# Two sandwich layers on eight cores: the last token tile finished and stored in quarters

## The edit

Tile 15 is taken out of the two loops of halves. It is cut into quarters of 1024 columns. Quarters 0 to 2 are scaled by ScalarE and added to by VectorE; quarter 3 is scaled and added to by GpSimd alone, after the same statistics. All four stores are issued by SP, in the order 0, 3, 1, 2, on a semaphore of their own, and SP waits for them. Seven semaphores that nothing used are dropped from the list, and two are new.

```diff
+        def last_part(q):
+            return slice(q * 1024, (q + 1) * 1024), f_o(30 + q // 2)[:, (q % 2) * 1024:(q % 2 + 1) * 1024]
...
 @blk.sync
+            for q in (0, 3, 1, 2):
+                if q == 3:
+                    s.wait_ge(sem["fog"], 1)
+                else:
+                    s.wait_ge(sem["fo"], 30 + q + 1)
+                cols, room = last_part(q)
+                s.dma_start(out_d[15 * 128:16 * 128, cols], room).then_inc(sem["stE"], 16)
+            s.wait_ge(sem["stE"], 64)
...
 @blk.vector
-                for h in range(2):
-                    add_residual(8 + i, h)
+                if i < 7:
+                    for h in range(2):
+                        add_residual(8 + i, h)
+            v.wait_ge(sem["ldG3"], 64)
+            for q in range(3):
+                cols, room = last_part(q)
+                v.wait_ge(sem["yt"], 30 + q + 1)
+                v.tensor_tensor(room, room, f_x(15)[:, cols], op=OP.add).then_inc(sem["fo"], 1)
...
 @blk.scalar
-            for i in range(8):
+            for i in range(7):
                 scale_y(8 + i, 0)
                 scale_y(8 + i, 1)
+            a.wait_ge(sem["ystat"], 16)
+            for q in range(3):
+                cols, room = last_part(q)
+                if q % 2 == 0:
+                    a.wait_ge(sem["stO%d" % ((30 + q // 2) % 3)], 160)
+                a.activation(room, f_y(15)[:, cols], AF.Identity, bias=NM[:, 15:16], scale=RS[:, 15:16]
+                             ).then_inc(sem["yt"], 1)
...
 @blk.gpsimd
-            for i in range(8):
+            for i in range(7):
                 store_out(8 + i)
...
+            cols, room = last_part(3)
+            g.wait_ge(sem["ldG3"], 64)
+            g.wait_ge(sem["stO1"], 160)
+            g.wait_ge(sem["ystat"], 16)
+            edge(g.tensor_scalar(room, f_y(15)[:, cols], RS[:, 15:16], NM[:, 15:16], OP.mult, OP.add))
+            g.tensor_tensor(room, room, f_x(15)[:, cols], op=OP.add).then_inc(sem["fog"], 1)
             for k in range(3):
-                g.wait_ge(sem["stO%d" % k], 16 * len(range(k, 32, 3)))
+                g.wait_ge(sem["stO%d" % k], 16 * len(range(k, 30, 3)))
```

More of the change, by code:

```diff
@@ L152 @@
          "tr", "tev", "mm", "blk", "ev1", "ev2", "bns", "self", "xp", "x1stat", "x1norm",
-         "ystat", "yt", "fo", "pool"]
-        + ["ldS%d" % i for i in range(STAGES)] + ["ldP%d" % i for i in range(STAGES)]
+         "ystat", "yt", "fo", "pool", "fog", "stE"]
+        + ["ldS%d" % i for i in range(STAGES)] + ["ldP%d" % i for i in (0, 1, 5, 6)]
         + ["ldX%d" % i for i in range(16)] + ["ldH%d" % i for i in range(16)] + ["ldR%d" % i for i in range(NRING)]
```

## The computation

```python
def _layernorm(x, axis=-1, eps=1e-5):
    m = jnp.mean(x, axis=axis, keepdims=True)
    v = jnp.var(x, axis=axis, keepdims=True)
    return (x - m) / jnp.sqrt(v + eps)

# x: (2, 8192, 4096) f32, weights (4096, 4096), mask: a pattern of 32 x 32 blocks
x = x + _layernorm(einsum('bsk,nk->bsn', _layernorm(x), weight1 * blockmask))
x = x + _layernorm(einsum('bsi,oi->bso', _layernorm(x), sign(weight2)) + bias)
```

## Where the time went without the edit

| what | value |
|---|---|
| median of 3 runs | 1934.36 us (1932.96 to 1937.94) |
| the profiled execution, its own time | 1937.42 us |
| its span, slowest core (core 4) | 1935.4 us |
| spans of the 8 cores | 1923.1 to 1935.4 us |
| TensorE busy | 1843.5 us, 95% |
| VectorE busy | 973.8 us, 50% |
| ScalarE busy | 484.1 us, 25% |
| GpSimd busy | 220.0 us, 11% |
| mean granted clock of TensorE | 0.980 to 0.988 of full |

### Profiler output for the unedited kernel

How to read it: one execution, slowest core, us unless ns; L and a number is a source line. 1 busy time by engine, 2 the same in 40 slices (tenths; PEclk the granted TensorE clock), 3 DMA queues, 4 the chain that set the end, 5 groups by cost and what they waited for, 6 DMA issues and landing times.

```text
span 1935.4 us, 25514 instructions; the slowest of 8 cores (1923.1 to 1935.4 us)
## 1 busy us (share of the span) xinstructions
PE 1843.5 (95%) x9128; PEld 873.1 (45%) x9216; DVE 973.8 (50%) x1452; ACT 484.1 (25%) x449; POOL 220.0 (11%) x417
## 2 busy tenths in 40 slices
PE   2699999999999999999999999999999999999996
PEld 2445444444444444444444444444444444444442
DVE  6777587966554421566432544533452333332465
ACT  4526100000000000034453534433420110110032
POOL 4224100000011110111000000000001001000110
PEclk7799999999999999999999999999999999999998
DMA  9998799989898853977799999999955566662393
GB/s 301 317 306 260 217 317 314 320 270 282 247 308 254 239 181 111 280 236 219 224 283 282 291 264 284 285 299 280 279 196 144 183 211 201 196 201 71 134 299 160
DMA packets 121693, 471.49 MB, mean 244 GB/s; under 512 B 13520, under 2 KB 13520, under 8 KB 106208
## 3 DMA queue, kind: packets, MB, share of 16 engines
q1 hardware_dynamic: 85248, 289.44, 50.1%
q0 software_dynamic: 36320, 180.40, 28.4%
HBM read 354.45 MB, written 115.34 MB: 243 GB/s over the span
## 4 chain that ended last, share of the span: by engine, by line
PE 85%; DMA 6%; ACT 3%; DVE 3%; issue 2%; POOL 1%; DVEq 0%; SPq 0%; ACTq 0%; POOLq 0%
PE pb L464 83%; DMA ST<-w2s 3%; PE pb L451 2%; ACT HT L777 1%; DVE BNX L631 1%; DMA HT<-x 1%; ACT HT L824 1%; DMA x1d<-HT 1%; DMA HT<-y1d 0%; DMA ST<-x 0%; DVE HT L692 0%; ACT RING L793 0%; DVE BNX L695 0%; DMA y1d<-YS 0%; DVE HT L687 0%
## 5 line engine op out<-in xcount | busy, mean ns | idle before, releaser
L464 PE MATMUL pb<-RING,HT 128*128 128x512 bf16 (+1 forms) x8104 | 1768.6, 379 | 7.8 <-ACT HT L777 3.0
L464 PEld LDWEIGHTS pb<-RING,HT 128*128 128x128 bf16 x8192 | 800.8, 98 | 965.3 <-issue 7.3
L647 DVE BATCH_NORM_STATS2 BNST<-YS 128x6 f32<-128x512 bf16 x240 | 151.1, 680 | 181.7 <-ACT YS L787 181.5
L709 DVE TENSOR_TENSOR YS<-pb,BIA 128x512 bf16<-128x512 f32 x112 | 77.1, 691 | 328.0 <-PE pb L464 327.7
L787 ACT ACTIVATE YS<-pb 128x512 bf16<-128x512 f32 x128 | 74.5, 599 | 572.8 <-PE pb L464 571.7
L622 DVE TENSOR_TENSOR RING<-ST,ME 128x1024 bf16<-128x1024 f32 x122 | 146.2, 1222 | 117.4 <-PE pb L464 62.0
L793 ACT ACTIVATE RING<-ST 128x1024 fp8e4<-128x1024 f32 x128 | 132.1, 1068 | 208.0 <-DMA ST<-w2s 207.2
L601 DVE TENSOR_REDUCE MR<-ST 128x1 f32<-128x1024 int32 x123 | 147.4, 1215 | 44.7 <-DMA ST<-mask 42.5
L816 ACT ACTIVATE ST<-HT,NM,RS 128x2048 f32<-128x2048 bf16 x32 | 65.7, 2088 | 382.7 <-DVE NM L594 378.2
L777 ACT ACTIVATE HT<-pb 128x1024 bf16<-128x1024 bf16 x128 | 121.9, 1042 | 80.6 <-PE pb L451 80.6
L451 PE MATMUL pb<-IDN,HT 128*128 128x128 bf16 x960 | 76.7, 249 | 64.9 <-ACT HT L824 53.8
(11 more groups left out here) (41 smaller groups left out, 292.1 us busy)
## 6 DMA issues: line engine op xcount, KB each, us to landing
ST<-w2s SPq DMA_DIRECT2D x128, 512.0 KB, 13.9
ST<-mask SPq DMA_DIRECT2D x123, 512.0 KB, 10.4
ST<-w1s SPq DMA_DIRECT2D x122, 512.0 KB, 13.7
ST<-x POOLq DMA_DIRECT2D x64, 512.0 KB, 12.9
out<-ST POOLq DMA_DIRECT2D x32, 1024.0 KB, 7.8
HT<-x SPq DMA_DIRECT2D x28, 1024.0 KB, 24.9
y1d<-YS POOLq DMA_DIRECT2D x32, 512.0 KB, 7.6
c1d<-RING POOLq DMA_DIRECT2D x32, 512.0 KB, 10.4
```

What stands on the lines that cost most here:

```text
L464: ins = t.matmul(bank(b), HT[:, c:c + 128], w[:, e * 512:(e + 1) * 512], start=(first and e == 0), stop=(last and e == 3))
L647: v.bn_stats(BNST[:, c:c + 6], YS[:, i * 512:(i + 1) * 512]).then_inc(sem["bns"], 1)
L709: v.tensor_tensor(YS[:, i * 512:(i + 1) * 512], bank(i), BIA[:, (slab % 2) * 512:(slab % 2) * 512 + 512], op=OP.add).then_inc(sem["ev2"], 1)
```

## Forecast, written ahead of the run

TensorE was taken to bound all but the last twenty microseconds, a chain of statistics, scale, add and store. Issuing the last store 2.5 us earlier gave 1934.4 - 2.5 = 1931.9 us (0.13%), range 1928.8 to 1935.6 us.

## Timing with the edit

New time over old: 0.9976, so close to no change.

The kernel after takes 1931.11 us, the one before 1934.92 us in the same comparison (medians of 15 runs each). The ratio is 0.9976, with a 95% interval of 0.9967 to 0.9986, that is 4.6 us less (2.7 to 6.4 us). Both sets hold some disturbed runs of 2100 us and more; the ratios here leave them out, the medians do not.

A forecast was written before the change was run, and what follows sets the result against it.

The forecast's parts named there:

- its one term: Tail behind the last matmul: the last store is issued about 2.5 us earlier, the whole saving counted in the sum.
- the 7.3 us from the last issue to the end of the span: End of the kernel before, to 1935.4 us: start of the transfer, bytes and completion; no separate saving in the sum.
- some time more: Behind the last issue: half the store size should save this, four issues instead of two cost some; no size given.
- The step that failed: Tile 15's additions: VectorE adds three quarters in 3.4 us instead of 4.5, ending near 1925.4, if GpSimd keeps up.
- VectorE's start: First addition of tile 15: with quarters it can begin after half a ScalarE operation, about 1.0 us earlier.
- a limit on a part of the gain: Last stores: the bytes limit part of the earlier last issue, 2 MB at 442 GB/s taking 4.7 us.
- and has a gap behind it: First store of tile 15: it starts some 2.7 us earlier than now, with a gap following it.
- the estimate of 1.2 to 2 us for its addition: GpSimd's quarter 3: about 1.05 us scaling plus this addition, ready at about 1923.2 to 1924.0 us, before or near quarter 1.
- The way to the other side: Tail: GpSimd and VectorE stretch, quarter 3 delays 1 and 2, SP's stores land slower; 1935.9 us; slower by over 0.3%: 0.03.

## Afterwards

### Why the prediction was right, and where it was not

The time that was forecast, 2.5 us less and within 0.3%, came out with 4.6 us less (interval 2.7 to 6.4 us), and the direction was right. But the path that was summed up is not the one that brought it: its one term, 2.5 us for an earlier issue of the last store, came to 0.5 us, and what it left without a number, the stretch from that issue to the end of the span, shrank by 3.5 us (7.3 to 3.8 on the slowest cores). That the sum lay near the outcome is luck.

**The main cause** is that the stores of the last tile are issued and awaited by SP and not by GpSimd. With that alone, the tile still in halves, the tail (the time from the end of the last tile's statistics to the end of the core's span, as a median of the eight cores) went from 14.8 to 11.4 us, that is 3.4 us less, where the whole change made it 3.9 us shorter. The time went to 0.9981 of the kernel before (0.9969 to 0.9993); the whole change gave 0.9976 (0.9967 to 0.9986). The two intervals overlap; it is the tails that tell the sizes. And with the tile in four quarters, all scaled by ScalarE and added to by VectorE, putting issue and wait back on GpSimd made the tail 3.6 us longer (9.7 to 13.3).

Two things make up the 3.4 us. The bytes start 0.8 us earlier: SP begins to issue 0.08 us behind the addition, GpSimd 0.55, and SP's issue is shorter too, 0.34 against 0.53 us. And behind the last byte 0.8 us pass until the span ends instead of 3.3. Moving only the issue or only the wait to SP brought 1.2 and 1.3 us; both were needed for the whole. The prediction named the 7.3 us from the last issue to the end of the span (start of the transfer, bytes, completion) and expected "some time more" from the half-sized last store, but had no term for the end behind the last byte getting shorter, though 3.3 us without a byte stood there in the trace before.

The Trainium skill, in "Advanced Engine Details and Errata", section "DGE: Hardware vs Software", gives a latency to the first byte of about 1 us for descriptors made by GpSimd and of about 600 ns for those made by hardware. The direction agrees: from the start of the first issue to the first byte it was some 1.1 us before (1925.90 to about 1927.0) and 0.8 us after (1921.23 to about 1922.0).

**The step that failed** is "the last addition ends near 1925.4 instead of 1927.6", that is 2.2 us earlier, with the last store issued about 2.5 us earlier behind it. The last addition ended 6.91 us behind the statistics in both kernels, and the last issue moved from 7.47 to 6.98 us, all of it SP's quicker answer. VectorE's start was indeed 0.9 us earlier (1.49 against 2.42 us behind the statistics), but GpSimd's addition for its quarter and VectorE's second one did not run side by side. GpSimd's stands in the trace from 1919.96, when VectorE's first addition was running until about 1921.16; VectorE's second, from 1921.07, ended at 1924.21, 1.07 us after GpSimd's end at 1923.14. It took 3.14 us where the others took 1.21 to 1.23. GpSimd's took 3.18 us, about 2.0 of it behind the end of VectorE's first. Without GpSimd's addition (its scaling kept) all three took 1.22 us and the last ended 1.9 us earlier, so it is the addition that does it and not the scaling, ScalarE or the stores. GpSimd therefore took about 2.0 us of VectorE's time to spare it 1.2. With the fourth quarter on ScalarE and VectorE too, four additions took 4.63 us against 5.42 for three, and the tail was 9.7 us against 10.9.

By the Trainium skill, "SBUF — State Buffer", section "SBUF: two separate sides", VectorE and GpSimd share one pair of ports by an exclusive lock for the whole instruction, which a VectorE operation with two SBUF inputs takes against a GpSimd operation that reads SBUF: the loser blocks. The trace agrees to the order and the lengths above.

**The bytes** were treated as a limit on a part of the gain. Once they run they are the limit: 2.1 MB at about 410 GB/s are 5.1 us (the prediction took 442 GB/s and 4.7 us from a stretch of 2 us), and in the kernel before they ran without a gap, from 6.4 to 11.5 us behind the statistics. As long as the DMA engines always have a store at hand, the time of the last issue is worth nothing and that of the first byte everything. With GpSimd's addition left out the last addition came at 4.99 us instead of the 6.12 us of four additions on VectorE, and the tail was 9.7 us with both. The prediction had the first store 2.7 us earlier "and has a gap behind it", and that was right: 2.8 us earlier, 0.8 of them by SP (6.4 to 5.6 us with halves) and 2.0 by the smaller first piece (5.6 to 3.6 us), with a hole of some 0.6 us. The hole is there because no second quarter was ready early enough: the first store's bytes were through at about 1923.35, GpSimd's quarter was ready at 1923.14 and its bytes came 0.8 us later, at 1923.9, and VectorE's second was ready only at 1924.21, held up by GpSimd's addition. GpSimd's quarter was thus ready 4.7 us behind the statistics, not 2.6 to 3.4 as estimated: the estimate of 1.2 to 2 us for its addition fits the addition itself, about 2.0 us, but had no wait for VectorE's in it. With all four quarters on VectorE there was no hole, and the bytes took 5.3 us instead of 6.0.

**The way to the other side** that was named had three parts. GpSimd and VectorE do hold each other up; that was real, and it took 1.3 us from the gain (10.9 us of tail against 9.7 without GpSimd's quarter). That GpSimd's quarter holds back quarters 1 and 2 in SP's order did not happen: it was ready 1.07 us before quarter 1. And that SP's stores take longer to land was the wrong way round: from issue to landing, a store of 1 MB took 3.9 and 4.2 us through SP's queue and 4.2 and 4.6 us through GpSimd's; one of half a megabyte, in the median of four, 2.9 and 3.3 us.

**The sum, as measured** on the slowest cores: bytes start 2.8 us earlier, run 0.9 us longer, and 2.1 us fewer follow them, 4.0 us; by the medians of the cores it is 3.9 us. The rest to the 4.6 us of the times lies within the interval.

### What to carry to other kernels

At the end of a kernel, look first at when the bytes of the last stores start, whether they run without a hole, and how long the span goes on behind the last one; the last arithmetic counts only if it moves one of the three. Here cutting the last tile into quarters was worth 1.5 to 1.8 us where VectorE made all four additions, and issuing and awaiting the last stores on SP, instead of GpSimd, was worth 3.4 to 3.6; only one of the two on SP brought 1.2 to 1.3. An addition of two tiles in SBUF that is handed to GpSimd beside VectorE's own must be weighed as a turn in one queue: here it cost 2.0 us for 1.2. The kernel after is therefore not the best of these: with all four quarters on ScalarE and VectorE the tail was 1.3 us shorter.

### What the runs showed of the hardware that was not expected

- The engine that waits for the last stores changes the end of the program: with stores through SP's queue, 0.8 us behind the last byte when SP waits and 3.1 us when GpSimd waits; through GpSimd's queue, 2.1 and 3.3 us. Of these, 0.2, 2.5, 1.5 and 2.7 us lie behind the landing of the last store.
- GpSimd's scaling of a quarter (one input, 1.18 us) ended before VectorE's first addition began, so these runs do not show whether it would hold one up; its addition (two inputs) and VectorE's ran strictly one after the other.
- Three quarters of 1024 columns in a row take ScalarE 3.50 us, so 1.17 each, and two halves of 2048 take it 4.08 us, so 1.02 for 1024 columns: cutting costs ScalarE about 0.15 us a quarter. VectorE takes 4.63 us for four quarters against 4.49 for two halves, nearly the same.
